# Issuing each context load behind the load of a row of maxima, one step sooner in SyncE's order

### What is the reference?

```python
B, S, S2, D, H = 16, 100, 361, 256, 16           # batches, queries, context rows, width, heads
x = x + tanh(g[0]) * attn0(layernorm(x), ctx, ctx, mask)   # ctx is (16, 361, 256)
x = x + tanh(gf[0]) * moe(layernorm(x))
x = x + tanh(g[1]) * attn1(layernorm(x), ctx)
x = x + tanh(gf[1]) * lora_experts(layernorm(x))
# attention: q = x @ Wq, k = ctx @ Wk, v = ctx @ Wv
# out = softmax(q @ k.T / sqrt(16), per head) @ v @ Wo
```

### Which lines change?

In the step function of SyncE the context load leaves the head of the step. It is issued for the batch behind, b+4 in place of b+3, right behind max_load of the same step. The first of these loads, that of batch 3, goes behind the first max_load ahead of the steps.

```diff
             def step(l, b, u, i, has_ctx, has_k, weights=None):
-                if has_ctx:
-                    ctx_load(l, b + 3, 1 - u, False)
                 if l == 1 and u == 0 and 2 <= b <= 12:
                     q_store(l, b // 2 + 1)
...
                     max_load(l, b + 1, 1 - u)
+                    if b + 4 < B:
+                        ctx_load(l, b + 4, u, False)
                     sp.wait_ge(sd["mload"][1 - u], 16 * (i + u + 1))
                     sp.sem_inc(s_held, 1)
                     k_load(l, b + 2, 1)
...
                 max_load(l, 0, 0)
+                ctx_load(l, 3, 1, False)
                 k_store(l, 2)
```

### What did one profiled run look like?

How to read it: one execution, slowest core, us unless ns; L and a number is a source line. 1 busy time by engine, 2 the same in 40 slices (tenths; PEclk the granted TensorE clock), 3 DMA queues, 4 the chain that set the end, 5 groups by cost and what they waited for, 6 DMA issues and landing times.

```text
span 886.0 us, 22331 instructions
## 1 busy us (share of the span) xinstructions
PE 790.4 (89%) x7992; PEld 609.0 (69%) x7992; DVE 578.8 (65%) x1773; ACT 471.9 (53%) x1012; POOL 213.7 (24%) x212
## 2 busy tenths in 40 slices
PE   5869999999999888899996698998999888898996
PEld 2547777777777664489974476766676666576996
DVE  3767777778777766565545776877788666574333
ACT  2445566566556556246652354655566555554453
POOL 2544132132224207400035522422221111000000
PEclk8889999999999999799997798999999999799999
DMA  8788888878877906423328977797789887000001
GB/s 191 160 195 199 159 157 169 161 153 179 164 163 151 195 3 181 137 85 119 121 81 164 169 140 148 147 192 154 148 173 181 161 177 155 11 1 1 19 18 38
DMA packets 153756, 117.87 MB, mean 133 GB/s; under 512 B 81565, under 2 KB 145161, under 8 KB 153641
## 3 DMA queue, kind: packets, MB, share of 16 engines
q1 hardware_dynamic: 146400, 107.93, 57.7%
q0 software_dynamic: 4096, 6.57, 3.0%
q10 hardware_dynamic: 3152, 1.96, 1.0%
HBM read 76.17 MB, written 38.30 MB: 129 GB/s over the span
## 4 chain that ended last, share of the span: by engine, by line
PE 56%; DMA 16%; SPq 10%; DVE 7%; issue 5%; ACT 4%; ACTq 1%; another core or an unknown queue 0%; POOL 0%; DVEq 0%
PE ps L1962 18%; PE ps L2080 7%; DMA cT<-in_ctxT 6%; PE ps L2106 6%; PE ps L2139 5%; PE ps L2129 4%; DMA QS<-mp 4%; DMA scr_q<-qp 4%; DMA QS<-scr_q 3%; PE ps L2125 3%; SPq L477 2%; PE ps L2400 2%; SPq L426 2%; PE ps L2163 2%; SPq L413 2%
## 5 line engine op out<-in xcount | busy, mean ns | idle before, releaser
L1017 ACT ACTIVATE prob<-ps 128x400 f32<-128x400 f32 (+1 forms) x384 | 182.5, 500 | 99.0 <-PE ps L2129 91.3
L2106 PE MATMUL ps<-KS,QS 96*100 96x361 bf16 x512 | 167.1, 342 | 20.3 <-DMA QS<-scr_q 8.2
L1575 DVE CUSTOM_DVE_ANT_0 ps<-ps,biasq 100x361 f32<-100x361 f32 x256 | 135.3, 543 | 53.0 <-PE ps L2106 49.3
L1579 DVE TENSOR_REDUCE mx<-ps 100x1 f32<-100x361 f32 x256 | 127.2, 527 | 62.6 <-PE ps L2106 56.7
L2129 PEld LDWEIGHTS ps<-QS,KS 98*128 98x128 bf16 x1536 | 110.2, 101 | 52.1 <-issue 11.8
L2129 PE MATMUL ps<-QS,KS 98*128 98x100 bf16 x1536 | 134.9, 212 | 7.5 <-ACT prob L1017 4.0
L2080 PE MATMUL ps<-cT,wk 128*128 128x361 f32 x256 | 101.2, 506 | 17.0 <-DMA cT<-in_ctxT 9.5
L2106 PEld LDWEIGHTS ps<-KS,QS 96*100 96x100 bf16 x512 | 64.4, 127 | 58.3 <-issue 14.2
L727 POOL TENSOR_TENSOR kp<-kr,kp 128x722 bf16<-128x722 f32 x32 | 48.7, 1523 | 200.1 <-ACT kp L988 199.9
L2139 PE MATMUL ps<-prob,V 128*17 128x100 f32 (+1 forms) x3072 | 82.6, 257 | 0.1
L2139 PEld LDWEIGHTS ps<-prob,V 128*17 128x17 f32 (+1 forms) x3072 | 67.2, 100 | 11.9 <-issue 8.2
(11 more groups left out here) (225 smaller groups left out, 1611.6 us busy)
## 6 DMA issues: line engine op xcount, KB each, us to landing
scr_k<-kp SPq DMA_DIRECT2D x93, 180.5 KB
KS<-scr_k SPq DMA_DIRECT2D x62, 270.8 KB
cT<-in_ctxT SPq DMA_DIRECT2D x32, 361.0 KB
KS<-scr_k SPq DMA_DIRECT2D x62, 180.5 KB
QS<-scr_q SPq DMA_DIRECT2D x60, 150.0 KB
KS<-scr_k SPq DMA_DIRECT2D x62, 90.2 KB
scr_q<-qp SPq DMA_DIRECT2D x42, 100.0 KB, 6.3
xg<-scr_x SPq DMA_DIRECT2D x32, 128.0 KB
```

What stands on the lines that cost most here:

```text
L1017: nc.scalar.activation(prob[0:KROWS[t], t, hg, :], ps[0:KROWS[t], c % 2, 0:HQ * S], ACT.Exp).then_inc(a["exp"], 1)
L1575: nc.vector.tensor_tensor_reduce(ps[0:S, banks[h % len(banks)], 0:S2], ps[0:S, banks[h % len(banks)], 0:S2], biasq[p][:, :], 1.0, -3.0e38, ...
L1579: nc.vector.reduce_max(mx[:, h:h + 1], ps[0:S, banks[h % len(banks)], 0:S2], axis=AX.X).then_inc(a["max"], 1)
L2106: mm(ps[0:S, banks[h % len(banks)], 0:S2], QS[p][0:SROWS, h, :], KS[p][0:SROWS, h * S2:(h + 1) * S2], start=True, stop=True).then_inc(a["s ...
```

### How fast was the old version?

| what | value |
|---|---|
| time, median of 3 runs | 879.46 us (876.39 to 882.55) |
| the profiled execution | 888.18 us, its span 886.0 us |
| mean granted TensorE clock | 0.952 |
| busy: TensorE matmul, VectorE, ScalarE, GpSimd | 89%, 65%, 53%, 24% |
| chain that ended last, by engine | PE 56%, DMA 16%, SyncE's queue 10%, DVE 7% |
| chain, lines of transfers | cT<-in_ctxT 6%, QS<-mp 4%, scr_q<-qp 4%, QS<-scr_q 3% |
| TensorE idle before L2080 (keys), ended by cT | 9.5 us, 11 times |
| SyncE at L389 (context load), held by L1962 (values) | 5.5 us, 6 times |
| half a batch's keys, scr_k to KS | 270.8 + 180.5 + 90.2 KB |
| half a batch's queries, scr_q to QS | 150.0 KB |
| a batch's key store, three parts | 180.5 KB each |
| a context load | 361.0 KB |

### What did the forecast say?

The prediction took TensorE as working nearly without a gap in the first attention's 17.3 us steps, transfers just fitting beside it. Stalls of 70 us less 15 us of context waits add 55 us: 934 us, range 900 to 968.

### Did it help?

Slower: a run takes 16.3% more time than it did.

| | before | after |
|---|---|---|
| time, median of 10 runs each | 881.68 us | 1026.32 us |
| ratio | | 1.1635, 95% interval 1.1594 to 1.1676 |
| the profiled execution, its span | 888.18 us, 886.0 us | 1022.41 us, 1020.3 us |
| mean granted TensorE clock | 0.952 | 0.889 |

A forecast was written before the change was run, and what follows sets the result against it.

The forecast's parts named there:

- That the load would gain only 0.25 us and SyncE would stand idle for some 6 us: First attention step: context load waits for values ending at 253.25, issued before at 253.50; SyncE idles from about 247.2.
- That the context's waits would vanish and give back up to 15 us: Second attention: waits on the context disappear, taking up to 15 us in all off the added step time.
- That the ninth score would stall for about 2.5 us in each step of the first attention, 3.3 in the second: TensorE waits for late keys and queries: 12 steps at 2.5 us and 12 at 3.3 us, 70 us.
- the landing: First attention: transfers start near 254.4, context 1.7 us, keys and queries 3.3 us, landing at about 259.5 to 260.
- the sum: Whole kernel: 70 us of stalls over 24 steps, less 15 us of context waits, so 55 us slower.
- The way to the other side: Keys land by 257.4 after all, context waits shrink by 12 us, giving 867 us; faster by over 1% 0.07.

### Why the direction was right and the size wrong

**Main cause.** Issuing the context load one step sooner in the order gained nothing, since its buffer comes free at the same moment as before, but its wait now stands ahead of the second half of the keys and queries in SyncE's program order. SyncE waits there for 141.1 us in all (5.5 before), TensorE waits for keys and queries for 109.9 us (8.2 before), and after 23 of the 24 long stalls (3 us and more) its ninth score runs at half clock (0.54 us in place of 0.32 to 0.36). TensorE's same matmuls took 48.2 us more in all. The wait alone, put into the kernel before with no transfer moved, made it 12.7% slower (993.31 us); the context load moved behind the second half of the keys and queries, with its wait still sooner than in the kernel before, left 1.8% (896.95 us) of the changed kernel's 16.4% (1026.32 us).

**That the load would gain only 0.25 us and SyncE would stand idle for some 6 us** was right: in one step of the first attention the maxima go out at 261.26 and the context at 267.72, with nothing between, and 141.1 us over 25 waits are 5.6 us each. The context goes out about 0.1 us behind the end of the values, where before it was 0.25.

**That the context's waits would vanish and give back up to 15 us** was right in kind: no wait of TensorE for the context is left. It gave back the 9.5 us that there were, and not 15. TensorE's other idle time shrank by some 6 us too, and why is not shown.

**That the ninth score would stall for about 2.5 us in each step of the first attention, 3.3 in the second**, was too small. It stalled for 3.9 us in 12 steps of the first and for 4.9 us in 12 of the second, and all waits for keys and queries together were 101.7 us more than before, where the prediction had 70. The step that failed was the landing. The prediction let the transfers finish one behind the other at one even rate of 211 GB/s, context in 1.7 us, then keys and queries in 3.3 us, 5.0 in all. In the step where the context went out at 243.83 us the transfers moved from 245.2, and the queries were in at about 251.8, 6.6 us later. The mean rate was near the one assumed: about 1,670 KB in the 7.4 us from 245.2 to 252.6 is 225 GB/s. But it was not even: 319 GB/s until 247.2, 147 until 250.6, 263 until 252.6. With the wait alone put into the kernel before, no context went ahead of them, and keys and queries took from 255.5 to 260.2 us, 4.7 us in place of 3.3; so most of what was missing lies with keys and queries and not with the context. The key store (541 KB, issued from 248.18) came beside them. Whether it took their share, or their own loads move slower than the mean, no run isolates. The Trainium skill, "DMA: Bandwidth & Descriptors", section "Queues, rings and completion order", says that a DMA's semaphore increment lands only after every earlier write of that DMA engine; the trace doesn't contradict it, and no run here separates it from plain sharing.

**What the sum had no term for** is the clock. TensorE's busy time rose from 790.4 to 838.6 us at equal work. Behind a stall of 4.2 us in the first attention the matmuls ran at a granted clock of 0.50 for some 5 us. The 48.2 us are the larger part of the miss: the sum 101.7 (keys) - 9.5 (context) - 6.1 (the rest of the idle time) + 48.2 (clock) gives the 134.3 us of span, where the prediction had 55 (70 - 15). Of the 79.3 us between the two, the clock is 48.2 and the longer stalls are 31.7. That the idle time is the reason was shown by filling it: nine useless matmuls per step in front of the ninth score of the changed kernel brought the granted clock from 0.889 to 0.971 and the time from 1026.32 to 989.46 us. The Trainium skill, "TensorE: Matmul & The Clock Gate", Part 1, "What's actually happening", puts it as "the default state is throttled, and activity releases the throttle"; the trace agrees, with 1.00 ahead of the 4.2 us stall and 0.50 behind it.

**The way to the other side**, keys that land by 257.4 after all because fewer transfers go ahead of them, didn't happen. One part of it was tested with the wait taken out: a 361 KB copy in front of the keys without a wait left the time as it was (874.67 against 871.31 us), since the keys had been issued 8.7 us ahead of their use. The slack was there for a transfer ahead, and not for a wait of 5 to 6 us, with that transfer or without it.

**Open** is what makes the last 1.8% with the context load behind the second half of the keys and queries. There the wait holds masks and key store only, 36.1 us in all, and TensorE's waits for keys and queries are 25.7 us, 17.5 us above those of before. 20.8 of these 25.7 us stand ahead of the first score of a step, mostly in the second attention (before 4.2 us). That score needs the first half of keys and queries, loaded only when the key store has landed. This fits a store that comes late, but no run moved the store alone.

### What carries over to other kernels?

On an engine that issues all transfers in one order, a load may be moved ahead of another only as far as its own wait is met there; look first when the wait is met, and then at who stands behind it. Here the buffer came free at 253.25 us, the load was already issued at 253.50, and there was nothing to win. When TensorE was nearly always busy and a stall of some microseconds comes into each step, add the half clock behind it to the sum: here it cost about half as much as the idle time did (48 beside 102 us).

### What did the runs show of the hardware?

- Useless work can shorten a kernel: 107.3 us of matmuls placed into the stalls of the changed kernel made it 37 us faster (1026.32 to 989.46 us; 31 us by the ratios to the kernel before), by the clock alone: TensorE's idle time fell by 81.2 us, less than was added, and the other matmuls took 63.1 us less. SyncE's wait for the values was nearly as long as without them (137.1 against 141.1 us).
- Stalls with a mean of 2.3 us (the bare wait, clock 0.899) cost as much busy time as stalls of 4.1 us (the change, 0.889): 839.6 and 838.6 us. In the first, one step (around 260 us) had a stall of 1.65 us and stayed at 1.00; another (around 302 us) had one of 1.41 us, and the clock stood at 1.00 ahead of it and at 0.50 behind it, its ninth score taking 0.54 us. So a stall of 1.4 us can bring the half clock, and one of 1.65 us need not; the bare wait's stalls go up to 4.3 us.
- 24 more transfers of 361 KB, from DRAM to DRAM, on DMA engines that were 62% busy over the span changed the time by less than 0.6% (874.67 against 871.31 us).
- DMA's rate is uneven within one batch of transfers in a row: 319, 147 and 263 GB/s in three stretches of 2 to 3.4 us, with the engines busy in all three. A landing time worked out from the mean rate (5.0 us) missed the measured 6.6.
